# Attention numerators, denominators and negated maxima moved between on-chip tiles by direct transfers, with ones laid between the heads' values

**Profile.** The page is one execution under the profiler, slowest core; times in us unless marked ns, Lnnn a source line. Parts: engine busy times, 40 slices in busy tenths (PEclk is TensorE's granted clock), DMA queues, the critical chain, the costliest instruction groups (busy, mean ns, idle before and its releaser), DMA issues.

```text
span 723.1 us, 9230 instructions
## 1 busy us (share of the span) xinstructions
PE 639.3 (88%) x3688; PEld 413.8 (57%) x3688; DVE 368.6 (51%) x530; ACT 295.0 (41%) x514; POOL 77.8 (11%) x107
## 2 busy tenths in 40 slices
PE   2999999999999989848989869797989789989986
PEld 2788888778888757636666633333444334333435
DVE  5576443365532457224664557566575668820013
ACT  3445332243321322113211047556565657675360
POOL 2000000000000072000002231102020202112010
PEclk9999999999999999887999969979595979975899
DMA  6323332011011114697200061515151611110013
GB/s 206 117 91 98 104 116 88 29 59 59 31 56 59 58 30 113 199 201 267 94 2 3 1 140 40 112 41 112 39 113 36 112 38 35 39 51 29 15 46 131
DMA packets 24634, 58.05 MB, mean 80 GB/s; under 512 B 7136, under 2 KB 7648, under 8 KB 24560
## 3 DMA queue, kind: packets, MB, share of 16 engines
q1 hardware_dynamic: 24304, 56.90, 27.9%
q0 software_dynamic: 288, 0.58, 0.4%
HBM read 42.39 MB, written 15.07 MB: 79 GB/s over the span
## 4 chain that ended last, share of the span: by engine, by line
PE 70%; DMA 14%; DVE 7%; ACT 6%; issue 1%; SPq 1%; POOLq 0%; POOL 0%; ACTq 0%; DVEq 0%
PE bank L1143 10%; PE bank L1126 10%; PE slot L882 8%; PE bank L882 7%; PE slot L883 7%; PE slot L884 7%; PE bank L884 7%; PE bank L883 7%; DMA heads_dram<-attn_lo 5%; PE slot L1049 5%; ACT probs L866 4%; DMA u_dram<-u_sb 3%; DMA den<-u_dram 2%; PE slot L1057 2%; DVE maxcol L1452 2%; DMA stage<-in_stream 2%
## 5 line engine op out<-in xcount | busy, mean ns | idle before, releaser
L866 ACT ACTIVATE probs<-bank 128x512 f32<-128x512 f32 (+2 forms) x320 | 155.8, 558 | 104.0 <-PE bank L1126 103.1
L1452 DVE TENSOR_REDUCE maxcol<-slot 128x2 f32<-128x1024 f32 (+2 forms) x112 | 125.8, 1145 | 57.1 <-PE slot L1049 35.1
L882 PE MATMUL slot<-xt_hi,ring_hi 128*128 128x512 f32 (+2 forms) x248 | 100.9, 407 | 20.5 <-DVE attn_lo L1408 17.0
L883 PE MATMUL slot<-xt_lo,ring_hi 128*128 128x512 f32 (+2 forms) x248 | 99.8, 402 | 0.0
L884 PE MATMUL slot<-xt_hi,ring_lo 128*128 128x512 f32 (+2 forms) x248 | 99.4, 401 | 0.0
L1143 PE MATMUL bank<-probs,v_sb 128*17 128x512 f32 (+3 forms) x768 | 95.4, 574 | 0.7 <-POOL probs L677 0.3
L1126 PE MATMUL bank<-qst,kst 50*128 50x512 f32 (+3 forms) x288 | 84.5, 480 | 11.7 <-ACT probs L866 11.4
L1126 PEld LDWEIGHTS bank<-qst,kst 50*128 50x128 f32 x288 | 39.0, 215 | 83.9 <-ACT probs L866 63.7
L1049 PE MATMUL slot<-kst,qst 48*128 48x512 f32 (+3 forms) x288 | 62.7, 418 | 17.8 <-DVE negm L1461 10.5
L677 POOL TENSOR_SCALAR_AFFINE_SELECT probs<-probs 128x512 f32<-128x512 f32 x64 | 42.0, 656 | 239.2 <-ACT probs L866 239.2
L882 PEld LDWEIGHTS slot<-xt_hi,ring_hi 128*128 128x128 f32 (+2 forms) x248 | 48.1, 194 | 33.0 <-issue 19.4
(11 more groups left out here) (182 smaller groups left out, 866.7 us busy)
## 6 DMA issues: line engine op xcount, KB each, us to landing
stage<-in_stream SPq DMA_DIRECT2D x43, 512.0 KB, 3.5
heads_dram<-attn_hi SPq DMA_DIRECT2D x8, 512.0 KB
heads_dram<-attn_lo SPq DMA_DIRECT2D x8, 512.0 KB
u_dram<-u_sb SPq DMA_DIRECT2D x16, 256.0 KB, 2.3
qst<-heads_dram SPq DMA_DIRECT2D x12, 256.0 KB, 5.2
kst<-heads_dram SPq DMA_DIRECT2D x12, 256.0 KB, 8.8
stage<-u_dram SPq DMA_DIRECT2D x16, 128.0 KB
stage<-den_dram SPq DMA_DIRECT2D x16, 128.0 KB
```

Source lines behind the costliest of these rows:

```text
L866: act.activation(probs[:, to:to + heads, 0:n], bank[b % 3][:, 0:heads * n].rearrange("p (h n) -> p h n", n=n), ACT.Exp, scale=HD ** -0.5). ...
L882: pe.matmul(out_ap, a[0], b[0], start=start, stop=False)
L883: pe.matmul(out_ap, a[0], b[1], start=False, stop=False)
L1452: dve.tensor_reduce(per_head[:, :, slots[0]:slots[-1] + 1], scores, AX.X, ALU.max).then_inc(S["max_free"], 1)
```

**Timings so far.**

| what | value |
|---|---|
| profiled execution, its own time | 725.12 us |
| its span in the profile | 723.1 us |
| mean granted TensorE clock | 0.912 of full speed |
| TensorE busy (matmul) | 639.3 us, 88% |
| VectorE busy | 368.6 us, 51% |
| ScalarE busy | 295.0 us, 41% |
| GpSimd busy | 77.8 us, 11% |
| chain that ended last, by engine | PE 70%, DMA 14%, DVE 7%, ACT 6% |

**Task.**

```python
def _L1_attn_ref(x, Wq, bq, Wk, bk, Wv, bv, Wo, bo):
    B, L, D, H = (32, 64, 512, 32)
    HD = D // H
    b, l, d = x.shape          # here 1, 1024, 512
    h, hd = (H, HD)
    q = (x @ Wq.T + bq).reshape(b, l, h, hd).transpose(0, 2, 1, 3)
    k = (x @ Wk.T + bk).reshape(b, l, h, hd).transpose(0, 2, 1, 3)
    v = (x @ Wv.T + bv).reshape(b, l, h, hd).transpose(0, 2, 1, 3)
    scores = jnp.einsum('bhqd,bhkd->bhqk', q, k) / math.sqrt(hd)
    causal = jnp.tril(jnp.ones((l, l), bool))
    scores = jnp.where(causal, scores, -jnp.inf)
    att = jax.nn.softmax(scores, axis=-1)
    out = jnp.einsum('bhqk,bhkd->bhqd', att, v)
    out = out.transpose(0, 2, 1, 3).reshape(b, l, d)
    return out @ Wo.T + bo
```

**Change tried.** Numerators and denominators leave the SBUF tile by direct transfers, eight per half group, each of 16 rows of 512. Each head's values now have 16 columns of ones beside them, shared by two heads (values, ones, values), so that the value product has 32 output rows, 16 of them the denominator; in odd heads the ones come first. The reciprocal is taken over the spread tile, 128 x 512, directly ahead of the division. The negated maxima go into the query stacks by four direct transfers. The scratch for software transfers is set smaller.

```diff
-        v_sb = sb(block1, "v_sb", [P, NT, HEADS, HD + 1])
+        v_sb = sb(block1, "v_sb", [P, NT, HEADS // 2, 3 * HD])
...
-        den = sb(block1, "den", [P, 2, DEN_COLS])
...
             def neg_max(g):
                 sp.wait_ge(S["m_free"], g + 1)
-                first = max_dram[g, 0]
-                sp.dma_start(bass.AP(first.tensor, first.offset, [[P, GH * NT], [GH * TOK, 2], [1, P]]),
-                             negm[:, g % 2].bitcast(F32)).then_inc(S["negm_stored"], 16)
-                sp.wait_ge(S["negm_stored"], 16 * (g + 1))
                 for side in range(2):
-                    first = max_dram[g, 0, 2 * side]
-                    at = SIDE * side + QK_ROWS
-                    sp.dma_start(queries(g)[at:at + 2].bitcast(F32),
-                                 bass.AP(first.tensor, first.offset, [[GH * TOK, 2], [1, 2 * TOK]])
-                                 ).then_inc(S[f"negm_landed{g % 2}"], 16)
+                    for part in range(2):
+                        row = queries(g)[SIDE * side + QK_ROWS + part:SIDE * side + QK_ROWS + part + 1].bitcast(F32)
+                        columns = negm[2 * NT * side:2 * NT * (side + 1), g % 2, part, :].bitcast(F32)
+                        sp.dma_start(row.rearrange("p b (i n) -> p (b i) n", n=P), columns
+                                     ).then_inc(S[f"negm_landed{g % 2}"], 16)
             def gather(g, half):
...
-                sp.dma_start(u_dram[e], u_sb[:, e % 2, :]).then_inc(S[f"u_stored{half}"], 16)
-                sp.wait_ge(S[f"u_stored{half}"], 16 * (g + 1))
-                to = (slice(GH * HD * (g % 2), GH * HD * (g % 2 + 1)), slice(half * HALF, (half + 1) * HALF))
-                sp.dma_start(u_all[to], bass.AP(u_dram.tensor, u_dram[e, 0].offset, [[32 * HALF, GH], [1, HD * HALF]])
-                             ).then_inc(S[f"u_landed{half}"], 16)
-
-                sp.dma_start(den[:, half, :],
-                             bass.AP(u_dram.tensor, u_dram[e, HD].offset,
-                                     [[32 * HALF, GH], [DEN_COLS, P // GH], [1, DEN_COLS]])
-                             ).then_inc(S[f"den_landed{half}"], 16)
-
-            def spread_den(g, half):
...
+                for hh in range(GH):
+                    for n, dst in enumerate((u_all, den_all)):
+                        to = HD * (GH * (g % 2) + hh)
+                        at = 32 * hh + HD * ((n + hh) % 2)
+                        sp.dma_start(dst[to:to + HD, half * HALF:(half + 1) * HALF], u_sb[at:at + HD, half, :]
+                                     ).then_inc(S[f"u_landed{half}"], 16)
...
-                    last = pe.matmul(bank[3][32 * hh:32 * hh + HD + 1, c0:HALF], v_sb[:, j, GH * g + hh, :],
+                    last = pe.matmul(bank[3][32 * hh:32 * hh + 2 * HD, c0:HALF], v_sb[:, j, (GH * g + hh) // 2, HD * (hh % 2):HD * (hh % 2 + 2)],
                                      probs[:, (GH * k + hh) % NPROB, 0:HALF - c0], start=(j == 0), stop=stop)
...
-            def invert_den(g, half):
-                dve.wait_ge(S[f"den_landed{half}"], 16 * (g + 1))
-                dve.reciprocal(den[:, half, :], den[:, half, :]).then_inc(S["den_inverted"], 1)
-
             def divide(m, half):
                 k = 2 * m + half
                 at = slice(half * HALF, (half + 1) * HALF)
-                dve.wait_ge(S[f"u_landed{half}"], 32 * (2 * m + 2))
+                dve.wait_ge(S[f"u_landed{half}"], 128 * (2 * m + 2))
+                then(dve.reciprocal(den_all[:, at], den_all[:, at]))
                 dve.tensor_tensor(u_all[:, at], u_all[:, at], den_all[:, at], ALU.mult).then_inc(S["attn_f"], 1)
...
-                    if s == LAG + 2 and g > 0:
-                        invert_den(g - 1, 1)
-                    if s == HT + LAG + 2:
-                        invert_den(g, 0)
```

More of the change, by code:

```diff
@@ L59 @@
 HEAD_ORDER = (0, 2, 1, 3)
-DEN_COLS = GH * HALF // P
 EPS = 1e-5
@@ L285, with build @@
 USER_AT = {u: n for n, (u, _) in enumerate(USERS)}
-def build(nc, stream, router1, x_in, vec, bias_rows, discount, expert_map, heads_dram, max_dram, u_dram, den_dram, out):
+def build(nc, stream, router1, x_in, vec, bias_rows, discount, expert_map, heads_dram, out):
     nodes = ExitStack()
@@ L391, in build @@
             "max_ready max_free max_joined m_ready m_hi m_free "
-            "q_stored k_stored stacks0 stacks1 stacks2 stacks3 negm_stored negm_landed0 negm_landed1 u_stored0 u_stored1 "
+            "q_stored k_stored stacks0 stacks1 stacks2 stacks3 negm_landed0 negm_landed1 "
             "st_ready exp_done masked pv_done u_free u_landed0 u_landed1 "
-            "den_landed0 den_landed1 den_inverted den_stored "
             "attn_f attn_hi_ready attn_lo_ready y_biased y_added o_ready out_sb_ready stored dve k_ones blank "
@@ L410, in head_rows, with wide @@
             return slice(SIDE * side, SIDE * side + rows)
+        def wide(ap, *dims):
+            return bass.AP(ap.tensor, ap.offset, [ap.ap[0], *[list(d) for d in dims]])
         def slot_of(user):
@@ L606, in _ @@
                         gather(g - 1, 1)
-                    if s == LAG + 3 and g > 0:
-                        spread_den(g - 1, 1)
                     if s == HT + LAG:
                         gather(g, 0)
-                    if s == HT + LAG + 3:
-                        spread_den(g, 0)
                     if s == MAX_END + 2 and 1 <= g < GROUPS - 1:
@@ L619, in _ @@
             gather(GROUPS - 1, 1)
-            spread_den(GROUPS - 1, 1)
             for t in range(NT):
@@ L655, in _ @@
                 pool.dma_start(row, bias_rows[n].partition_broadcast(P)).then_inc(S["bias_landed"], 16)
-            pool.memset(v_sb[:, :, :, HD:].rearrange("p t h d -> p (t h d)"), 1.0).then_inc(S["k_ones"], 1)
+            pool.memset(v_sb[:, :, :, HD:2 * HD].rearrange("p t h d -> p (t h) d"), 1.0).then_inc(S["k_ones"], 1)
             pool.wait_ge(S["xn_ready"], 2 * NT)
@@ L799, in neg_max_hi @@
                 if g >= 2:
-                    act.wait_ge(S["negm_stored"], 16 * (g - 1))
+                    act.wait_ge(S[f"negm_landed{g % 2}"], 64 * (g // 2))
                 act.activation(negm[:, g % 2, 0, :], slot_of(("m", g))[0:GH * NT, 0, 0:P], ACT.Copy, scale=-1.0
@@ L807, in take_u @@
                 if g >= 1:
-                    act.wait_ge(S[f"u_stored{half}"], 16 * g)
+                    act.wait_ge(S[f"u_landed{half}"], 128 * g)
                 act.activation(u_sb[:, e % 2, :], bank[3][:], ACT.Copy).then_inc(S["u_free"], 1)
@@ L838, in _ @@
                 act.wait_ge(S["v_done"], t + 1)
-                act.activation(v_sb[:, t, :, 0:HD], bank[t % 4][:].rearrange("p (h d) -> p h d", d=HD), ACT.Copy
+                act.activation(wide(v_sb[:, t, 0, 0:1], (3 * HD, HEADS // 2), (2 * HD, 2), (1, HD)),
+                               bank[t % 4][:].rearrange("p (h b d) -> p h b d", b=2, d=HD), ACT.Copy
                                ).then_inc(S["v_free"], 1)
@@ L1123, in score @@
                 if s == 0 and place == 0:
-                    pe.wait_ge(S[f"negm_landed{g % 2}"], 32 * (g // 2 + 1))
+                    pe.wait_ge(S[f"negm_landed{g % 2}"], 64 * (g // 2 + 1))
                 rows = head_rows(hh, ST_ROWS)
@@ L1235, in turned_lo @@
                 last.then_inc(S["x_free"], 1)
-            def wide(ap, *dims):
-                return bass.AP(ap.tensor, ap.offset, [ap.ap[0], *[list(d) for d in dims]])
             def route(n_tok, routes, e):
@@ L1511, in _ @@
             attn_split_lo(KD - 1, 0)
-            invert_den(GROUPS - 1, 1)
             def take_out_project(t):
@@ L1545 @@
     }
-    nc = bacc.Bacc("TRN2", target_bir_lowering=False, num_devices=1)
+    nc = bacc.Bacc("TRN2", target_bir_lowering=False, num_devices=1,
+                   dynamic_dma_scratch_size=8192)
     args = [nc.dram_tensor(f"in_{n}", a.shape, mybir.dt.from_np(a.dtype), kind="ExternalInput").ap()
@@ L1551 @@
     heads_dram = nc.dram_tensor("heads_dram", (KD, 2, 2 * GH, 2 * HD, TOK), F32).ap()
-    max_dram = nc.dram_tensor("max_dram", (GROUPS, 2, GH, TOK), F32).ap()
-    u_dram = nc.dram_tensor("u_dram", (2 * GROUPS, P, HALF), F32).ap()
-    den_dram = nc.dram_tensor("den_dram", (2 * GROUPS, GH, HALF), F32).ap()
-    build(nc, *args, heads_dram, max_dram, u_dram, den_dram, y)
+    build(nc, *args, heads_dram, y)
     result = run_bass_kernel_spmd(nc, [{f"in_{n}": a for n, a in arrays.items()}], core_ids=[0])
```

**Effect.** New time over old: 0.9823, so faster.

The changed kernel took 712.96 us (median of 11 runs, 706.42 to 722.55), the kernel before 726.01 us beside it (median of 10 runs). The ratio is 0.9823, with a 95% interval of 0.9763 to 0.9882: 1.8% faster, with the interval on both sides of 2%. The ratio leaves out the executions of either kernel that fell in a slower state. The profiled execution has a span of 710.5 us against 723.1 us, 12.6 us less.

A forecast was written before the change was run, and what follows sets the result against it. The prediction took VectorE's queue to bound the attention loop, where it waits for the denominators. From 720.2 us it took 25 and 2.6 us off and added 8 us for the wide reciprocals: 700.6, predicted as 701 us, range 686 to 714.

The forecast's parts named there:

- What bounds the loop: Attention loop: VectorE's queue sets the end; it waits 73.0 us at the small reciprocal, and TensorE stands 14.5 us.
- The gain from the wait: Groups 1 to 4: without the denominator round trips a group takes 30.5 us, 6.3 us less each, 25 us in all.
- The duration of the wide reciprocal: VectorE, eight times: a reciprocal over 512 columns takes an estimated 3 us, with 8 us as upper bound.
- What the reciprocal gives back: Groups 2 and 4: four reciprocals among row maxima hold TensorE up by perhaps 2 us each, 8 us back.
- slower case: Wide reciprocal costs the full 8 us, TensorE's clock falls four times, 4 x 10.5 us against 27.6 gained: 735 us; chance 0.05.
- A term put at nothing: The other four wide reciprocals on VectorE have no maxima behind them; no cost was added for them.
- The end: End of the kernel: TensorE's 2.6 us wait for the last normalized half goes, as eight direct transfers replace four in a row.
- The larger chance: Whole kernel: faster by over 2% at 0.71, against 0.24 for within 2% and 0.05 for slower by over 2%.

**Why the forecast's direction and range held, and where its terms were off.**

The main cause: the change took VectorE's wait for the denominators out of the queue in which it also takes the row maxima, worth about 32 us in groups 1 to 4 of the loop, and put the reciprocal over 512 columns into the same queue as one block, which gave 21 us of it back. What is left is 11.3 us in these groups and 1.9 us at the end. With the reciprocal left out the kernel took 690.39 us, and groups 1 to 4 of it 115.3 us; with it whole 712.96 us and 136.3 us; with it in four pieces 696.55 us and 116.0 us, the difference between the first and the last standing in the traces mostly ahead of group 1, where no division is.

- **What bounds the loop.** The forecast said that VectorE's queue does: while it waits for the denominators it takes no row maximum, TensorE finds no free PSUM slot, and its clock falls. That held. The kernel before with nothing changed but the steps at which the small reciprocals and the transfers behind them stand took 0.9609 of its time, all transfers through DRAM still in it; groups 1 to 4 lost 27.0 of the 32.2 us by that alone. The Trainium skill, "PSUM — Partial Sum Buffer", in "Engine vs sequencer instructions", says that VectorE's queue is strictly first in, first out; the trace agrees: in the kernel after, a row maximum begins at 489.24 us, right behind a reciprocal and its multiply that began at 485.26 us.
- **The gain from the wait was sized too small.** The forecast put a group without the wait at 30.5 us, which gave 25 us in four groups. Without the wait and without any wide reciprocal such groups took 28.8 to 28.9 us, so 8.1 us fell away in each, 32.2 us in all (147.55 - 115.33). The 30.5 us were a later group of the kernel before, 28.7 us long, and 1.8 us more because that group was taken to bring few row maxima. That reading was wrong: it has 21 row-maximum instructions, 22.3 us of VectorE's time, as group 1 has (21, 22.0 us). What it lacks is the wait, which was 0.20 and 0.64 us there. Nor was the wait as long as read: of its 73.0 us only 16.1 us stood in groups 1 to 4 and 56.0 us behind the last row maximum. That these 16.1 us cost 32.2 us goes with the granted clock, 0.77 to 0.86 in groups 1 to 4 and 1.00 in the later group.
- **The duration of the wide reciprocal was right.** 3 us were estimated, 3.34 us measured; with 250 ns for 16 columns that is 6.2 ns for each further column. The Trainium skill, "VectorE: DVE Perf Modes", in "First, the fixed hardware budget", says that the reciprocal is an iterated division with a repeat count of 8. At the 0.96 GHz that the page gives for this engine, eight cycles for each of 512 columns would be 4.3 us, an estimate from that page; the trace shows 3.34 us, and the measurement decides.
- **What the reciprocal gives back was the step that failed most.** The forecast took four of them among row maxima, at steps 1 and 9 of groups 2 and 4, at perhaps 2 us each, 8 us. Against the kernel with the reciprocal left out they cost 21.0 us in groups 1 to 4, 10.5 us for each pair. The stands themselves were not put too low: 1.68 and 0.89 us in group 2, 1.69 and 0.90 us in group 4, 5.2 us in all. But it counted TensorE's stand and not what follows it: 1.68 us of standing came before some 20 us in which the granted clock was mostly 0.50. It had used that very effect for the wait that goes away, and for its slower case, but not for its own sum; the slower case put 10.5 us, for which it gave no working, on each of the four, and the runs show 10.5 us for two. With only the second of each pair in place, groups 2 and 3 together were 3.5 us longer than with none, and with both 10.5 us longer.
- **A term put at nothing.** The forecast had the other four reciprocals without maxima behind them and so without a cost. The first of group 6 came ahead of the last row maximum and of ScalarE's copy; TensorE stood 1.68 us there too, and group 6 took 33.7 us against 31.2 us with the reciprocal left out.
- **How the block acts.** It holds TensorE in two ways that end within 0.1 us of each other. The forecast had one: the row maxima. TensorE's wait in the trace names the other: ScalarE, whose queue stands until the division is done because the rounded copy of the normalized half is next in it. With that copy a step later, which cut ScalarE's stand from 2.44 to 1.28 us, groups 2 and 4 stayed at 38.3 and 41.1 us, and TensorE's wait was 1.56 us behind a row maximum; so the row maxima are enough. In group 6, where TensorE puts no more scores into a slot, it stood 1.68 us behind ScalarE; so ScalarE's queue is enough as well, and the forecast did not have it.
- **The end.** The forecast took TensorE's last wait of 2.6 us as gone. It fell to 0.6 us and the end became 1.9 us shorter: the eight transfers hold the sync queue for 4.96 us, and the reciprocal of 3.35 us now lies between landing and division.
- **The sum.** Forecast -25, -2.6 and +8, so 701 us from 720.2 us, 19.6 us less; the trace gave -32.2, -1.9 and +21.0, and 0.6 us more in the rest, and beside the 726.01 us of the kernel before the changed one took 13.1 us less. The two errors in the loop have opposite signs, so it is partly luck that 712.96 us fell within the range, near its upper end. The larger chance had gone to more than 2% faster; it became 1.8%, with an interval from 1.2% to 2.4%.

How much of the 10.5 us of a pair is standing and how much is work at the lower clock was not separated: no run here stops TensorE and keeps its clock.

**What to carry to other kernels.**

An engine whose queue also empties another engine's buffers must have neither a wait for a transfer nor a long single operation among that work: move the wait to where its data has landed, and cut the operation into pieces no longer than those it stands among. When TensorE stands even briefly in a loop, count what follows at the lower clock, for what is added as well as for what is taken away. A stretch of the same loop that is undisturbed, such as group 5 here at 28.7 us, is a better measure of what is to be gained than the wait that the profile names. Ask also which other queue stands until the long operation is done; here that was ScalarE's.

**What the runs showed that I had not expected.**

- After the change TensorE stood for 1.68 us at 489 us, and the granted clock was then 0.50 from 495 to 510 us, before it rose in the next stretch (0.69) and was 1.00 from 515 us. Before the change, a single stand of 4.05 us at 464 us was followed by 0.50 from 470 to 480 us. The shorter stand went with the longer fall.
- VectorE can be busy all the time, 5.00 of 5 us in a stretch, and hardly hold TensorE up. With the same total work, 3.3 us blocks made a group of 39.3 us and 0.94 us blocks one of 29.1 us.
- Moving VectorE's waits of the kernel before, and the transfers behind them, by a few steps (0.9609) brought about twice what the change brought with new transfers, a new layout and no DRAM in the way (0.9823).
